# A decoder block on one core: the cross-attention's last batch gets an order of its own, which routes the batch before it inside the loop

### What does this kernel compute?

```python
x = x + attn(layernorm(x), ...)                       # softmax(-arccosh(...)) over 256 keys
x = x + xattn(layernorm(x), ctx, ctx, mask, ...)      # 16 heads, 512 keys
# experts
logits = -dist2(x, keys) + x @ rw.T + rb
topv, topi = top_k(logits, 4);  w = softmax(topv)
fused = sum_k w[k] * (gelu(x @ w1[e].T + b1[e]) @ w2[e].T + b2[e])   # e = topi[k]
x = x + fused
```

### What does the change do?

The loop of the last batch takes a table of its own, `T_LAST`. It brings the items of batch 5 and 6 forward by one to four steps, adds `n3`, `lg` and the placing products for batch 6, and the first turn of batch 7, and moves the steps of DVE and ACT with them. The placing products of the last two batches become an item of their own, `pl`. The row of batch 6 is written by DVE instead of POOL. The tail keeps batch 7 alone. A separate edit at the start of the experts lets DVE split the first weights before it splits the first rows.

```diff
+        T_LAST = (("s1", 0, 0), ("n3", -2, 1), ("turn0", -1, 2), ("lg", -2, 3), ("turn1", -1, 4), ("tr", -1, 6),
+                  ("proj", -1, 8), ("n3", -1, 11), ("lg", -1, 12), ("turn0", 0, 13), ("pl", -1, 14))
-        T_TAIL = (("turn0", B - 1), ("n3", B - 2), ("lg", B - 2), ("turn1", B - 1), ("tr", B - 1), ("proj", B - 1),
-                  ("n3", B - 1), ("lg", B - 1), ("tr", B))
+        T_TAIL = (("turn1", B - 1), ("tr", B - 1), ("proj", B - 1), ("n3", B - 1), ("lg", B - 1), ("pl", B - 1))
+        PICK_AT, CHOSEN_AT, WEIGH_AT = at_step(6, 4), at_step(5, 4), at_step(10, 6)
+        STATS_AT, ROOT_AT, REFINE_AT = at_step(12, 8), at_step(13, 9), at_step(14, 10)
...
@@ POOL, loop over batches @@
-                if b:
+                if 0 < b < B - 1:
                     normal_rows(g, b - 1)
@@ ACT, loop and tail @@
+                    if b == B - 1 and hs == 13:
+                        pick_weights(B - 2)
...
-            t_copy("n3", B - 2)
             out_copy_x(B - 1, 1)
-            pick_weights(B - 2)
@@ PE, item @@
-                elif n == "tr":
-                    for tt in range(TN) if c < B else ():
+                elif n in ("tr", "pl"):
+                    for tt in range(TN) if n == "tr" else ():
                         ins = pe.transpose(bps[:, tt * P:(tt + 1) * P], On[:, tt, :], ident[:, :])
-                    if c:
-                        pe.wait_ge(pick_rdy, c)
+                    if n == "pl" or 1 <= c <= B - 2:
+                        pe.wait_ge(pick_rdy, c + (n == "pl"))
@@ DVE, back_at @@
-                    if b < B:
-                        i = dve.tensor_copy(OnT[:, :], bps[:, 0:N])
-                        if b == 0:
-                            i.then_inc(t_dve, 1)
-                    if b:
+                    i = dve.tensor_copy(OnT[:, :], bps[:, 0:N])
+                    if not 1 <= b <= B - 2:
+                        i.then_inc(t_dve, 1)
+                    else:
                         place(b - 1)
+                elif n == "pl":
+                    place(b)
@@ DVE, loop and tail @@
+                    if b == B - 1:
+                        if hs == 10:
+                            normal_rows(dve, B - 2)
+                        if hs == 12:
+                            chosen(B - 2)
+                        if hs == 13:
+                            weigh(B - 2)
-            back_at("turn0", B - 1)
-            choose(B - 2)
-            chosen(B - 2)
             back_at("turn1", B - 1)
-            weigh(B - 2)
             back_at("tr", B - 1)
...
@@ DVE, start of the experts @@
-            for t in range(2):
-                x_low(t)
-                at.append(stage_low(t))
+            at.append(stage_low(0))
+            x_low(0)
+            x_low(1)
+            at.append(stage_low(1))
```

More of the change, by code:

```diff
@@ L365, in decoder_block, with at_step @@
                   ("k0", 2, 12), ("k1", 2, 13), ("q0", 2, 14), ("k2", 2, 15))
-        T_TAIL = (("turn0", B - 1), ("n3", B - 2), ("lg", B - 2), ("turn1", B - 1), ("tr", B - 1), ("proj", B - 1),
-                  ("n3", B - 1), ("lg", B - 1), ("tr", B))
-        DVE_KINDS = ("kv0", "kv1", "turn0", "turn1", "lg", "tr", "proj", "ks", "pq")
+        T_LAST = (("s1", 0, 0), ("n3", -2, 1), ("turn0", -1, 2), ("lg", -2, 3), ("turn1", -1, 4), ("tr", -1, 6),
+                  ("proj", -1, 8), ("n3", -1, 11), ("lg", -1, 12), ("turn0", 0, 13), ("pl", -1, 14))
+        T_TAIL = (("turn1", B - 1), ("tr", B - 1), ("proj", B - 1), ("n3", B - 1), ("lg", B - 1), ("pl", B - 1))
+        DVE_KINDS = ("kv0", "kv1", "turn0", "turn1", "lg", "tr", "proj", "pl", "ks", "pq")
+        def at_step(usual, last):
+            return (usual,) * (B - 1) + (last,)
+        PICK_AT, CHOSEN_AT, WEIGH_AT = at_step(6, 4), at_step(5, 4), at_step(10, 6)
+        STATS_AT, ROOT_AT, REFINE_AT = at_step(12, 8), at_step(13, 9), at_step(14, 10)
         DVE_ITEMS = (("k0", 0), ("k1", 0), ("k2", 0), ("k3", 0), ("nx", 0))
@@ L387, in t_loop @@
         def t_loop(b):
-            own = [((n, b + d), hs) for n, d, hs in T_LOOP if 0 <= b + d < B]
+            own = [((n, b + d), hs) for n, d, hs in (T_LOOP if b < B - 1 else T_LAST) if 0 <= b + d < B]
             return sorted(own + [((n, c), hs) for n, c, hs in T_EXTRA.get(b, ())], key=lambda x: x[1])
@@ L914, in _ @@
                         mask_k(b + 1)
-                    if b >= 2 and hs == 6:
+                    if b >= 2 and hs == PICK_AT[b]:
                         pick_weights(b - 2)
+                    if b == B - 1 and hs == 13:
+                        pick_weights(B - 2)
                     if b == 0 and hs == 8:
                         inverse_root_x(1)
-                    if b and hs == 13:
+                    if b and hs == ROOT_AT[b]:
                         inverse_root(b - 1)
@@ L1330, in _ @@
             pe.wait_ge(e_rdy, HS * B)
-            pe.wait_ge(*t_emptied("tr", B))
+            pe.wait_ge(*t_emptied("pl", B - 1))
             pe.wait_ge(map_rdy, 1)
@@ L1576, in tile_map @@
             def tile_map():
-                dve.wait_ge(*t_emptied("tr", B))
+                dve.wait_ge(*t_emptied("pl", B - 1))
                 rch.step(dve.tensor_tensor(LOW[:], iota_f[:, :].unsqueeze(2).broadcast_to([P, E, E]),
@@ L1761, in _ @@
                             keys_values(n, c)
-                        elif at == hs and n in ("turn0", "turn1", "tr", "proj"):
+                        elif at == hs and n in ("turn0", "turn1", "tr", "proj", "pl"):
                             back_at(n, c)
@@ L1774, in _ @@
                         normal_x(1)
-                    if b >= 2 and hs == 5:
+                    if b >= 2 and hs == CHOSEN_AT[b]:
                         chosen(b - 2)
-                    if b >= 2 and hs == 10:
+                    if b >= 2 and hs == WEIGH_AT[b]:
                         weigh(b - 2)
-                    if b and hs == 12:
+                    if b and hs == STATS_AT[b]:
                         stats(b - 1)
-                    if b and hs == 14:
+                    if b and hs == REFINE_AT[b]:
                         refine(b - 1)
-            back_at("turn0", B - 1)
-            choose(B - 2)
-            chosen(B - 2)
+                    if b == B - 1:
[5 more added lines that the diff above has]
+                            weigh(B - 2)
             back_at("turn1", B - 1)
-            weigh(B - 2)
             back_at("tr", B - 1)
@@ L1795, in _ @@
             weigh(B - 1)
-            back_at("tr", B)
+            back_at("pl", B - 1)
             tile_map()
```

### What does the profiler show before the change?

The page is one execution under the profiler, slowest core; times in us unless marked ns, Lnnn a source line. Parts: engine busy times, 40 slices in busy tenths (PEclk is TensorE's granted clock), DMA queues, the critical chain, the costliest instruction groups (busy, mean ns, idle before and its releaser), DMA issues.

```text
span 889.1 us, 16678 instructions
## 1 busy us (share of the span) xinstructions
PE 710.9 (80%) x5484; PEld 471.4 (53%) x5484; DVE 670.4 (75%) x1642; ACT 579.5 (65%) x770; POOL 489.4 (55%) x578
## 2 busy tenths in 40 slices
PE   3335668787787787999999999999980799999970
PEld 2134346455464464444544444444430799999970
DVE  4669999999999998788789888888444355555534
ACT  2525899899999988145675766766641477777740
POOL 2225786877977885415043464553557266666660
PEclk9855555565565555569999999999995799999995
DMA  9970000000000200050230110000005122222219
GB/s 295 336 244 0 1 1 1 1 0 1 1 1 1 72 1 1 1 191 3 86 99 25 32 32 21 23 14 14 25 25 190 46 82 77 83 74 83 74 54 236
DMA packets 63011, 56.62 MB, mean 64 GB/s; under 512 B 9712, under 2 KB 57200, under 8 KB 62800
## 3 DMA queue, kind: packets, MB, share of 16 engines
q1 hardware_dynamic: 53648, 43.04, 16.7%
q0 software_dynamic: 5056, 10.43, 3.5%
q10 hardware_dynamic: 4224, 2.10, 1.0%
HBM read 25.97 MB, written 29.57 MB: 62 GB/s over the span
## 4 chain that ended last, share of the span: by engine, by line
PE 58%; DVE 22%; issue 9%; POOL 4%; DMA 3%; ACT 2%; ACTq 1%; DVEq 0%; SPq 0%; POOLq 0%
PE ops L1204 7%; PE slot L1309 7%; PE slot L1180 5%; PE slot L1017 5%; DVE S_YZ L1458 4%; PE bps L1322 4%; DVE S_FB L1429 4%; PE ops L1322 4%; PE slot L1188 4%; DVE S_YZ L1447 3%; PE bps L1054 3%; PE tps L1166 3%; DVE X_junk L1488 3%; PE ops L1040 2%; POOL rows L689 2%
## 5 line engine op out<-in xcount | busy, mean ns | idle before, releaser
L571 POOL TENSOR_TENSOR S_YZ<-S_YZ 128x512 f32<-128x512 f32 x128 | 189.4, 1516 | 60.1 <-ACT S_YZ L775 59.9
L826 ACT ACTIVATE B_W<-slot 128x1024 f32<-128x1024 f32 x128 | 131.2, 1026 | 92.0 <-PE slot L1188 92.0
L1488 DVE CUSTOM_DVE_ANT_0 X_junk<-tps,X_MB 128x512 bf16<-128x512 f32 x240 | 156.2, 688 | 32.2 <-PE tps L1166 31.3
L723 POOL DMA_INDIRECT picks<-F_ROUT,F_GOAL x94 | 104.8, 1115 | 72.5 <-DVE F_ROUT L1823 54.4
L1017 PE MATMUL slot<-S_UQT,S_UKT 32*128 32x256 f32 x256 | 81.4, 471 | 64.1 <-DVE S_YZ L1447 62.8
L1458 DVE SCALAR_TENSOR_TENSOR S_YZ<-S_YZ 128x1024 f32<-128x1024 f32 x64 | 109.0, 1722 | 0.0
L1017 PEld LDWEIGHTS slot<-S_UQT,S_UKT 32*128 32x128 f32 x256 | 54.9, 295 | 92.8 <-DVE S_YZ L1447 74.5
L689 POOL DMA_INDIRECT rows<-B_ROW,B_IDX x64 | 63.0, 985 | 48.6 <-DVE B_ROW L1559 28.3
L1429 DVE TENSOR_SCALAR S_FB<-slot 128x512 f32<-128x512 f32 x112 | 74.8, 684 | 17.2 <-PE slot L1021 16.4
L1021 PE MATMUL slot<-S_GQT,S_GKT 32*128 32x256 f32 x256 | 82.5, 440 | 0.0
L1166 PE MATMUL tps<-X_KFT,X_QFT 24*128 24x512 f32 x240 | 79.4, 520 | 3.4 <-DVE X_MX L1488 1.1
(11 more groups left out here) (289 smaller groups left out, 1596.7 us busy)
## 6 DMA issues: line engine op xcount, KB each, us to landing
rows<-S_blank SPq DMA_DIRECT2D x17, 1040.0 KB, 12.4
F_RIN<-rows SPq DMA_DIRECT2D x47, 130.0 KB, 2.1
B_W<-w1T SPq DMA_DIRECT2D x16, 256.0 KB, 4.4
F_W<-w2T SPq DMA_DIRECT2D x16, 256.0 KB, 5.0
X_CT<-ctxT SPq DMA_DIRECT2D x8, 256.0 KB, 4.6
B_W<-picks SPq DMA_DIRECT2D x8, 256.0 KB, 8.6
B_W<-picks ACTq DMA_DIRECT2D x8, 256.0 KB, 8.8
picks<-F_ROUT,F_GOAL POOLq DMA_INDIRECT x94
```

The costliest lines, as they stand in the source:

```text
L571: g.tensor_tensor(Y[:, n % YR], Y[:, n % YR], Zr[:, n % ZR], ALU.add).then_inc(f_rdy, 1)
L723: g.indirect_dma_start(out=picks[:, :], out_offset=bass.IndirectOffsetOnAxis(ap=GOAL[:, s, i:i + 1], axis=0), in_=ROUT[:, s, i, :], in_off ...
L826: act.activation(W[:, at:at + 2, 2 * j:2 * j + 2, :].rearrange("p h t n -> p h (t n)"), E_BANKS[k % 2][:, :, :], ACT.Exp, scale=SCALE).the ...
L1488: dve.tensor_tensor_reduce(out=junk[:, i, :], in0=bank, in1=MB[:, c % 2, t, :], scale=1.0, scalar=-3.0e38, op0=ALU.add, op1=ALU.max, accum ...
```

### What were the times without the change?

| what | us |
|---|---|
| median of three runs | 886.62 |
| runs | 892.05, 886.62, 886.38 |
| the profiled execution | 891.15 |
| its span, first to last instruction | 889.1 |
| PE busy (80% of the span) | 710.9 |
| DVE busy | 670.4 |
| ACT busy | 579.5 |
| POOL busy | 489.4 |
| mean granted clock of TensorE | 0.783 |

### What did the forecast say?

PE bounds the loop, batch 7's own chain the gap before the experts. Sends 3.01 us earlier plus 1.32 at the experts' start give 4.3, hence 882.3 us against the median; own range 881 to 884.5, with rivals 880 to 888.

### Faster or slower?

The changed kernel takes **882.57 us** (median of five runs, 882.24 to 884.55); the kernel before, run beside it, 887.79 (five runs). Two later sets of twelve runs each gave 0.9949 and 0.9942.

The account below looks back on a forecast made before the run.

Parts of the forecast that it names:

- The loop: Batch 7's loop on PE: moved items add 1.38 us, waits 0.46 and 0.10; last products end at 660.10.
- the waits at steps 11 and 12: Batch 7's loop: PE waits for operands of batch 6's `n3` and `lg`, 0.10 us for both, ends 0 and 1.0 each.
- The tail: Loop's last products to batch 7's addition to `X`: one chain left, 4.1 us instead of 8.53.
- Addition to `IDX`: After the tail: same instructions in the same order, 9.94 us, so `IDX` is done at 674.14.
- POOL: Before batch 7's sends: POOL finishes batch 6's sends at 671.1, preparing at 671.9, then waits 3 us.
- The cover: Batch 6's sends cost nothing if they end before 674.1; batch 5's sends ahead of them are out by about 657.
- The experts' start: DVE splits first weights before first rows: `hidden` 1.32 us earlier, ends 0 and 1.32.
- the first rival: Batch 7's sends: DVE's map holds them up until it ends, taking 2.9 us back: 885.2; chance 0.06.
- The second: Tail: batch 6's places come late, its sends run into batch 7's, POOL sets the end: 885.3 us; chance 0.05.
- The third: Gap before the experts: eight of sixteen sends (10.2 us) and 1.3 go: 875.1; chance 0.04.
- The fourth: Batch 7's loop, step 11: PE waits 3.1 us for DVE's row write, clock falls: 894.4; chance 0.04.
- The fifth: Whole run: change works, but its median lies as high in the scatter as the profiled execution: 886.8 us; chance 0.13.

### Why was the prediction right?

The forecast was 882.3 us, the median is 882.57. That the two agree to 0.3 us is partly luck: the forecast counted from the first three runs of the kernel before (886.62), five have 887.79, so the gain in the medians is 5.2 us where 4.3 was forecast. The test of the mechanism is the trace. Set out by the prediction's own steps (before, the loop's products end at 658.24; the prediction counted from 658.16, the start of the turn behind them, so 0.08 of the first two rows is a matter of counting):

| step | forecast | measured |
|---|---|---|
| loop's last products end | 660.10 | 660.15 |
| from there to batch 7's addition to `X` | 4.10 | 4.26 |
| from there to `IDX` done | 9.94 | 10.11 |
| from there to the first send | 0.78 | 0.77 |
| from there to `hidden` | 16.69 | 16.14 |
| `hidden` | 691.61 | 691.43 |

- *The loop.* From its first exponential to its last it grew by 2.10 us (268.32 to 270.42), forecast 1.94. The wait for POOL's row at step 1 was 0.56, forecast 0.46, and the waits at steps 11 and 12, put at 0.10, show no row of their own. That leaves 1.54 for these and the moved items together, put at 1.48.
- *The tail.* 4.26 lies between the two sums, 3.78 at the upper clock and 4.47 at the lower. The granted clock fell during the projection: 1.00 until 663, 0.73 from 663 to 664, 0.50 from there on. Its 1.09 thus lies between the 1.22 of the earlier trace rows and the 0.71 of the kernel that reports the first copy early, where the addition follows the last exponential by 6.09 us instead of 6.47. In the two further profiles of the changed kernel the projection took 1.23 and the same stretch 6.60.
- *Addition to `IDX`.* The 0.17 too many lie in DVE's row write, 1.18 where the earlier trace rows have 1.01. The prediction took 1.01 as the price beside sends; it is 1.00 without any, and 1.01 to 1.20 with them in the traces here. In the two further profiles it was 1.01 and 1.02, and this step took 9.97.
- *POOL.* It was through with batch 6's sends at 669.15, not 671.1, and waited 5.71 us, not 3: batch 6's places came out of the loop at 658.22 and the sends began at 659.00, where I had put 660.9 as the latest. The cover was thicker than needed. Batch 5's sends were out at 655.64 (654.67 + 0.97); the estimate was 657.
- *The experts' start.* The mis-sized term: 1.32 forecast, while the distance from the first row turn to `hidden` shrank by 1.51 (3.09 to 1.58), and the old order put back cost the same 1.5 to 1.6. The second tile's turn took nothing back. Of the 0.19 too little, 0.10 is that the rows' low part came sooner after the turn (it ended 1.52 after its start, 1.62 before), and 0.09 the shorter hop to `hidden`; the prediction had taken only the difference of two ends. A further 0.36 came from the last send to the first row turn (5.60 for 5.88) and from the sends' pace (8.96 for 9.04 over seven), which no edit touched.
- *DVE's map and the sends.* Batch 7's first four sends went 1.30, 1.28 and 1.28 us apart, the first three of them beside the map, which ends at 678.13. So the first rival is refuted. What the prediction took from the Trainium skill, "SBUF — State Buffer", section "SBUF: two separate sides", it read too widely: the page says that the sends' descriptors cannot be written while VectorE runs an operation in a mode that uses two ports, which is not said of every operation of the map. That DVE can hold up a send shows in this trace at another place, beside the row write (1.21 us for a send instead of 0.97; in which mode that write runs no row tells), and the prediction's argument, the pace beside the map, does not touch it.
- *The rivals.* The second (POOL sets the end) falls with POOL's wait of 5.71 us. The third (half the sends go) falls with the experiment without batch 6's sends: 0.54 us. The fourth did not happen, but its mechanism is shown: with the write at POOL's price PE stands 3.97 us and the clock falls. The fifth asked whether the median would lie high in its scatter; it did not.
- *Beyond `hidden`.* The span fell by 6.3 us, 2 more than the sum: 0.2 ahead of the loop, 1.15 between `hidden` and `outputs` (5.52 to 4.37, where the clock rose earlier), 0.64 behind it. The stretch between `hidden` and `outputs` took from 4.25 to 5.68 us in the kernels without the extra products, whatever their edit, so I do not credit it to the change. In the two further profiles of the changed kernel loop start to `hidden` was 303.67 and 303.74 (303.91 in the first), so the forecast's part repeats; forecast -4.33, measured -4.32, -4.56 and -4.49, all against the one profile of the kernel before.

### What carries over to other kernels?

A long run of transfers on the chain of waits is worth only as much as it is later than what else its last member waits for: compare the moment when its operand is ready with the moment when its engine is free, and take the difference as the price (0.5 us here, out of 10). When work is moved into a loop that is bound by an in-order engine, the wait at its new place costs more than its length if the engine's clock falls with it, so the producer may have to move to a faster engine together with the consumer, as here. A gap at a change of stage is shortened by its own chain of dependent operations, one operand at a time, and each removed wait shows the next.

### What did the runs show of the hardware that was not expected?

- DVE operations with two inputs stretched beside POOL's tensor writes: 0.15 to 0.45 us for 128x8, 0.36 to 0.78 for two of 128x64. Beside POOL's sends the map's operations of 128x256 kept their length (0.42 in both kernels), and the sends kept their pace.
- DVE's row write (two of 128x512) and a send held each other up: 1.00 us for the write without sends, up to 1.20 with them; 1.21 or 1.22 for the send that began during it, 0.97 for others. Beside DVE's split of the first weights one send took 1.25 us in two of nine traces and kept its 0.97 in the others.
- POOL wrote a 128x512 tile in 0.69 us with constants as scalars, while the row write of the same shape, with scalars from a tile, took 2.07 (4.14 for two). The two also differ in where they write (one tile without gaps, rows of 130 words), so which of the two costs the time is not shown.
- A wait of 3.97 us inside the loop was followed by some 8 us at the lower clock. In the gap before the experts, the hidden products behind the added ones ran at the upper level where PE had stood idle 2.00 and 2.02 us, and at the lower one where it had stood idle 2.92.
